# Layer 1 feed-forward: all score matmuls of a tile issued before the second product of an older tile's feed-forward

**Profiler page.** The page is one execution under the profiler, slowest core; times in us unless marked ns, Lnnn a source line. Parts: engine busy times, 40 slices in busy tenths (PEclk is TensorE's granted clock), DMA queues, the critical chain, the costliest instruction groups (busy, mean ns, idle before and its releaser), DMA issues. The chain is left out here.

```text
span 1298.6 us, 32072 instructions; the slowest of 8 cores (1287.0 to 1298.6 us)
## 1 busy us (share of the span) xinstructions
PE 1138.4 (88%) x12372; PEld 766.3 (59%) x12372; DVE 788.6 (61%) x2062; ACT 732.9 (56%) x1464; POOL 303.9 (23%) x265
## 2 busy tenths in 40 slices
PE   6998989977989788999999999998767889889786
PEld 2775746645556356776667667676544456449473
DVE  3732446647845477777867877885269944354332
ACT  3423422227857367777767777776358867235242
POOL 1110000000000364554645546451043000020100
PEclk9997989988999999999999999999769999899976
DMA  2000083013000235334442533331088005000000
GB/s 59 14 2 2 1 261 105 1 34 64 2 1 1 74 101 166 100 107 129 133 145 64 178 93 107 84 100 51 15 219 206 16 13 189 1 1 1 1 2 3
DMA packets 52179, 92.34 MB, mean 71 GB/s; under 512 B 9651, under 2 KB 27693, under 8 KB 50717
## 3 DMA queue, kind: packets, MB, share of 16 engines
q1 hardware_dynamic: 50689, 89.50, 25.0%
q10 hardware_dynamic: 1340, 0.80, 0.3%
HBM read 69.63 MB, written 20.64 MB: 70 GB/s over the span
## 5 line engine op out<-in xcount | busy, mean ns | idle before, releaser
L1687 PE MATMUL ps<-work,prob 128*128 128x128 f32 (+1 forms) x768 | 119.6, 281 | 17.8 <-ACT prob L1727 10.9
L1687 PEld LDWEIGHTS ps<-work,prob 128*128 128x128 f32 (+1 forms) x768 | 93.8, 146 | 58.3 <-ACT prob L1727 38.4
L223 ACT ACT_TABLE_LOAD x81 | 103.9, 1283 | 32.0 <-PEq L145 30.7
L2445 POOL TENSOR_TENSOR rows<-rows,sined 128x1024 f32<-128x1024 f32 x48 | 113.3, 2361 | 32.4 <-DVE sined L2343 32.4
L2064 PE MATMUL ps<-Wqkv,shifted 128*128 128x512 f32 x192 | 101.4, 633 | 15.3 <-POOL shifted L2455 3.8
L2440 POOL TENSOR_TENSOR rows<-rows,lengths 128x1024 f32<-128x1024 f32 x48 | 91.1, 1901 | 89.0 <-DVE lengths L2315 87.4
L211 PE MATMUL ps<-idle 128*128 128x512 bf16 x352 | 97.6, 407 | 7.9 <-PEq L145 7.9
L1751 DVE TENSOR_REDUCE top<-ps 128x1 f32<-128x512 f32 (+1 forms) x128 | 72.5, 581 | 51.1 <-PE ps L1678 50.9
L1727 ACT ACTIVATE prob<-ps,top 128x154 f32<-128x154 f32 (+1 forms) x192 | 83.0, 496 | 9.8 <-DVE top L1751 9.1
L2235 ACT ACTIVATE square<-ps 128x512 f32<-128x512 f32 x96 | 57.0, 597 | 29.0 <-PE ps L2064 27.2
L1654 ACT COPY turned<-ps 128x512 f32<-128x512 f32 (+1 forms) x104 | 60.2, 580 | 19.7 <-PE ps L1687 19.5
(11 more groups left out here) (569 smaller groups left out, 2521.3 us busy)
## 6 DMA issues: line engine op xcount, KB each, us to landing
by_window<-values_of_tokens SPq DMA_DIRECT2D x48, 512.0 KB, 6.3
values_of_tokens<-values SPq DMA_DIRECT2D x24, 512.0 KB, 3.1
Wqkv<-in_L_ffn_Wqkv SPq DMA_DIRECT2D x6, 1536.0 KB, 10.1
relative<-shared SPq DMA_DIRECT2D x8, 768.0 KB, 8.4
window<-relative SPq DMA_DIRECT2D x32, 160.0 KB, 5.9
Wo<-in_L_ffn_Wo SPq DMA_DIRECT2D x6, 512.0 KB, 7.2
gate<-in_L_ffn_gate SPq DMA_DIRECT2D x9, 256.0 KB, 7.8
up<-in_L_ffn_up SPq DMA_DIRECT2D x9, 256.0 KB, 8.0
```

Of the source, the lines that this page charges most:

```text
L223: self.nc.scalar.activation(self.spare[:, self.tables - 1:self.tables], self.const["cols"][:, 0:1], func)
L1687: mm = nc.tensor.transpose(turned_at(i)[:, g, k, :], prob[:, i % PR, g, a:a + m], core.const["ident"])
L2445: nc.gpsimd.tensor_tensor(a, a, sined[:, kind, :], ALU.add).then_inc(added, 1)
```

**Old kernel.**

| | before |
|---|---|
| time, median of 3 runs | 1303.56 us (1302.92 to 1306.08) |
| time of the profiled execution | 1300.52 us |
| span of its slowest core (core 5) | 1298.6 us |
| spans of the 8 cores | 1287.0 to 1298.6 us |
| granted TensorE clock of the cores, mean | 0.942 to 0.951 of full speed |
| busy, share of the span | PE 88%, DVE 61%, ACT 56%, POOL 23% |
| PE busy in 640 to 720 us, inside the block | 75.33 us of 80, clock 0.98 |
| DVE, ACT, POOL busy in the same stretch | 61.81, 59.48, 40.96 us |

**Computes.**

```python
def attn_layer(x, Wqkv, qs, ksc, Wo):
    q, k, v = split(x @ Wqkv, 3)               # INNER = 16 heads x 64
    q, k = l2norm(q) * qs, l2norm(k) * ksc     # per head
    q, k = rotary(q), rotary(k)
    out = local_attention(q, k, v)             # windows of 32, softmax over 64 keys
    return out @ Wo

def ffn_layer(x, g, bln, W1, b1, W2, b2):
    xn = (x - mu) / sqrt(var + 1e-05) * g + bln
    a, gate = split(xn @ W1 + b1, 2)
    return a * gelu(gate) @ W2 + b2            # the second product

for i in range(6):
    x = attn_layer(shift_tokens(x), ...) + x
    x = ffn_layer(shift_tokens(x), ...) + x
```

**Modification.** On TensorE, in every step, the second half of tile `b`'s score matmuls is issued straight after the first half; `narrow(e)` comes behind them and ahead of `project_out(c)`, instead of between the two halves. No instruction is added or removed, and the lists of the other engines stay as they are.

```diff
                 if live(b):
                     begin_scores(b)
                     scores(b, 0)
+                    scores(b, 1)
                 if live(e):
                     narrow(e)
-                if live(b):
-                    scores(b, 1)
                 if live(c):
                     project_out(c)
```

**Forecast.** Each step was taken as a loop of TensorE and VectorE, the gain bounded by TensorE's idle. From 1303.6 us, 0.35 us x 21 steps = 7 us, at most 12 us, gave 1296.5 us, range 1290.5 to 1301.

**Effect.** Run time went down by 0.84%.

| | before | after |
|---|---|---|
| time, median of 6 runs each | 1305.49 us | 1294.34 us |
| ratio, 95% interval | | 0.9916 (0.9896 to 0.9936) |
| span of the slowest core | 1298.6 us | 1291.3 us |
| mean span of the 8 cores | 1292.9 us | 1284.1 us |
| PE busy, share of the span | 88% | 87% |

The change makes the kernel 0.84% faster; the medians differ by 11.2 us, and the interval of the ratio is 8.4 to 13.6 us. The new time lies inside the range that was given (1290.5 to 1301 us). In the changed file the lines of VectorE and GpSimd are one lower, so L2371 of before is L2370 here.

A forecast was written before the change was run, and what follows sets the result against it.

The forecast's parts named there:

- The first half of the prediction's mechanism: TensorE to VectorE: scores ready about 0.85 us earlier, VectorE gains 0.59 us, feed-forward addition still finds second product done.
- The size of a step's gain: TensorE's idle per step: all 0.20 us before the probabilities plus 0.15 us before the projection, 0.35 us, at most 0.54 us.
- don't move: Square root and reciprocal ahead of GpSimd's scaling stay put; scaling ends at 654.94 us, so the copy moves only 0.15 us.
- slack: VectorE: the rest of its 0.59 us gain, beyond what returns to TensorE, was to become slack.
- the prediction's rival: GpSimd's chain alone sets the step: only 0.15 x 21 = 3 us come, 1300.5 us, no change; chance of same 0.2.
- the sum of 7 us: Whole block: 0.35 us a step x 21 steps = 7 us gained, at most 12 us.
- The forecast rival: Second product ends 0.8 us later, next projection starts 0.3 us later each step, 1310 us; chance of slower 0.04.

The follow-up runs named there:

- second trace: The changed kernel run and profiled once more, unaltered: ratio 0.9895 (0.979 to 1.0) against the kernel before the change, undisturbed step 17.95 us.

**Why the prediction was right, and which of its steps were mis-sized.**

The main cause, shown. The kernel became about 11 us faster (ratio 0.9916, 0.9896 to 0.9936) because VectorE starts the maximum of the scores earlier. Before the change each step was a loop of TensorE up to the last score, VectorE from the maximum to the probabilities (8.99 us without a notable gap), and TensorE again. The undisturbed step fell from 18.61 to 17.95 us. With TensorE's new order kept but the maximum held back until the second product had ended, the step was 18.52 us and the kernel no faster (ratio 1.0011, 0.997 to 1.0053).

The first half of the prediction's mechanism, right. It said that the scores would be ready about 0.85 us earlier, that VectorE could use 0.59 us of it because its reciprocal then came first, and that the addition behind the maximum would still find the second product done. The scores are ready 1.03 us earlier, counted from the mask product. The maximum starts at 707.11 us straight behind the reciprocal that began at 706.84 us, 0.67 us earlier against it than before, and the copy to the shifted input does not wait for the addition at all.

The size of a step's gain, wrong: 0.35 us forecast, with 0.54 us as the most, and 0.66 us measured. The prediction bounded what returns to TensorE by the idle that TensorE shows, 0.20 us ahead of the probabilities and 0.34 us ahead of the projection, and of the latter it counted only 0.15 us, since the square root and the reciprocal ahead of GpSimd's scaling "don't move". That is the step that failed: they do. The reciprocal stands 8.63 us behind TensorE's turning of the probabilities before and after the change, so in the next step it comes earlier by what this one gained. The step is a closed loop, and nearly all of VectorE's 0.59 us came back in every step; nothing of it became slack.

The idle of TensorE was no bound for two more reasons. Part of its wait stood inside a row that looked busy: the second projection, four matmuls that follow VectorE's rotations, took 2.31 us before and 1.88 us after, 0.43 us less. And TensorE's own list became 0.36 us shorter from the mask product to the end of the output projection (5.02 to 4.66 us), where it now changes between the 64x32 score tiles and full products less often; the prediction moved the second product's 0.87 us and counted nothing for this. Of the sum, 0.43 + 0.20 + 0.36 = 0.99 us, 0.33 us went into more idle ahead of the first projection. The shorter list gives nothing by itself: it was there too when the maximum was held back, and that step was only 0.09 us shorter than before the change.

What holds the step now, half right. The prediction saw that GpSimd's scaling, behind square root and reciprocal, would limit the copy to the shifted input. It does, and so does VectorE's maximum behind the same reciprocal. With ScalarE's square root moved ahead of its copy of y, the step fell on from 17.95 to 17.59 us (ratio of the kernel 0.9882, 0.9848 to 0.9916). The same move in the kernel before the change left the step at 18.62 us. So the prediction's rival, that GpSimd's chain alone set the step before the change and only 3 us would come, did not hold.

What the prediction did not see: idle in which TensorE waits for nothing that the profile shows grew from 8.4 to 15.2 us over the block (14.3 us in a second trace). So 0.66 us in about 21 steps, 13.9 us, became 7.7 us in the block's mean (10.0 us in the second trace). That the sum of 7 us came near this is luck: a gain counted too low met a loss not counted. The mean span of the 8 cores fell by 8.8 us, 7.7 us of it in the block. The rest lies in stretches ahead of and behind it, where nothing was changed; it was not followed.

The forecast rival, a second product so late that the addition and the next projection slip and the kernel takes 1310 us, did not come about: the second product ends at 707.59 us, inside the maximum that ends at 708.27 us.

**To carry to other kernels.**

Where TensorE hands a result to another engine and waits for the answer, work that nobody waits for belongs behind the hand-over; what that is worth is read from the consumer's idle just before it takes the result (0.59 us here), not from TensorE's idle alone. In a loop of two engines, ask of every chain that is said to stay put whether it starts from the loop itself. A row of few matmuls that lasts longer than its fastest instance (2.31 against 1.88 us) can hide a wait. Before counting on a step's gain in full, look which chain is next (here through the square root) and whether the disturbed steps have the same slack as the others.

**What the runs showed of the hardware.**

The idle by issue, in which TensorE waits for nothing that the profile shows, goes mostly with the arrival of instructions. On core 5 after the change TensorE stood still for 2.98 us in the middle of one group of small matmuls. The queue of the loads from 660 to 663.5 us, and that of the instructions from 661 to 667 us (packets, MB, share of 16 engines):

```profile
q1 hardware_dynamic: 105, 0.97, 96.7%
...
q8 instruction: 1, 0.02, 1.1%
```

and TensorE at that time:

```profile
662.49 1.13 PE L2136 MATMUL ps<-turned,by_window 64*64 64x32 f32 x62
666.59 0.32 PE L2136 MATMUL ps<-turned,by_window 64*64 64x32 f32 x2 [2.98 <-issue]
```

The one packet of the instruction queue, 16 KB, started at 663.98 us, when the engines had been nearly full with other loads, and landed at 665.03 us; TensorE went on 1.56 us later. Over the 8 cores, all 38 such stops of over 0.5 us before the change, and 75 of 82 after it, ended 1.1 to 1.6 us after a packet of this queue had landed; such moments make up 7% of the block's time. In the other six traces it was 285 of 363 stops, and only 25 of 44 with the small weight loads, so not every stop is of this kind.

Loads have a part in it. With the weight loads cut short the idle fell from 15.2 to 6.7 us and the block from 424.8 to 413.4 us, with TensorE's instructions unchanged. Before the change the loads' queue had kept the 16 engines more than half busy, in the 3 us ahead of the packet, for 82% of the packets with a stop behind them and for 30% of the others; after the change it was 54% and 36%. How loads delay a fetch stays open: the packets themselves took about as long beside loads as without them (after the change a median of 1.06 us with the engines over 80% busy, 1.09 us with them under 5%). How much of the growth comes from the unbroken run of 128 score matmuls and how much from the shorter step was not separated, and the kernel with both of them and the early square root had only 10.0 us.

The stops also cost clock. In the block the granted clock fell to half, 1.2 of 2.4 GHz, for 3.4 or 6.8 us at a time: in 6 places on the 8 cores before the change (2.6 us a core), in 18 after it (8.5 us a core), in 9 in the second trace (4.3 us a core). Each time TensorE had just stood still for 1.3 us or more. Behind the stop of 2.98 us two products of the value projection took 2.07 us instead of 1.12 us.

The Trainium skill, "Runtime: NRT & Kernel Launch", section "Instruction fetch mechanics", says that instructions are refilled in blocks of 16 KiB, each worth 256 instructions, by a DMA queue of the sequencer, and that the cost of crossing a block is "mostly hidden". The trace agrees on the block: the packets have 16384 bytes, and 60 of them fell into core 5's block after the change, with some 15,500 matmuls and weight loads. By count it also agrees on the second, since about one packet in 13 before the change and one in 6 after it had a stop of over 0.5 us behind it. But here, where small matmuls follow each other every 10 to 20 ns, what was not hidden is large enough to take back half of a gain.
